# Weight gathers in groups of four, token sums as appended columns, the third chunk on GpSimd, and a raw turn of ctx

### What is the reference?

```python
# dequantisation: w4 is 4 bits of a word, z4 4 bits of a zero word, g_idx[k] the group of row k
W[k, n] = (w4[k, n] - (z4[g_idx[k], n] + 1)) * scales[g_idx[k], n]

def xattn(key, value, query):                # key = value = ctx
    sim = softmax(einsum('ncs,nds->ncd', key, query) * KC ** -0.5, axis=1)
    return einsum('ncd,nds->ncs', sim, value)

def ffn(x):                                  # 512 -> 1376 -> 512
    h = silu(x @ Wg) * (x @ Wu)
    return h @ Wd

x = x + tanh(g_xattn) * xattn(ctx, ctx, layernorm(x))
x = x + tanh(g_ffn) * ffn(layernorm(x))
```

### What was edited?

- Gathers are issued four at a time into a ring of four banks (it was three), after fixed projections. The order `picked` takes gate and up of the second and third chunks of one row tile together, so that a group has four different row places. The first chunk's places are two, so its group of four uses each twice. Projections go by row tile and then by gate and up.
- The sums of tokens over groups are no matmuls of their own any more: 8 columns of one-hots are appended to the first chunk's gate tiles and 10 to the down tiles, and the result is copied, turned and split as before.
- All eight tiles of the third chunk and the last four down tiles (it was the last six) are copied and centred by ScalarE and multiplied by GpSimd.
- Context is turned without its mean taken off; VectorE centres it while copying it out of PSUM, with sums that a matmul spreads over the rows. Everything centred is scaled by 512, and this is taken back later. GpSimd makes the centred context and places the scales in the table to be turned; the down scales are loaded once and not four times. The loads of constants, integers and scales are one. The down one-hots, the unpacking of the first words and the table turns move later.
- The output's right half is finished and stored first; the left half is made and stored in two quarters.

```diff
...
-LAST = 6
+DIRECT = 7
+LATE = 2 * KT + DT - DIRECT
...
+        RING = 4
 
         def acc_bank(c, gu):
-            return (2 * c + gu) % 5
-
-        def last_scale_ps(i):
-            return psum[:, (2, 4)[i % 2]]
+            return (2 * c + gu) % 4
+
+        jobs = [(c, gu, t) for c in range(3) for t in range(KT) for gu in range(2)]
+        GU_JOBS = len(jobs)
+        LATE_JOBS = 2 * 2 * KT
+
+        picked = [(0, gu, t) for t in range(KT) for gu in range(2)] + [(c, gu, t) for t in range(KT) for c in (1, 2) for gu in range(2)] + [
+            (3, 0, i) for i in [*range(DIRECT, DT), *range(DIRECT)]]
 
         def gather_bank(n):
-            return psum[:, 5 + (n + 1) % RING]
-
-
-        jobs = [(c, gu, t) for c in range(3) for gu in range(2) for t in range(KT)]
-        GU_JOBS = len(jobs)
-        RING_JOBS = GU_JOBS + DT - LAST
+            return psum[:, 4 + n % RING]
...
+            sp.dma_start(tables[:, 0:C_COLS + I_COLS + S_COLS], tables_in).then_inc(tables_loaded, 16)
+            sp.dma_start(words[0][:, :, :], words_in[0]).then_inc(words_loaded[0], 16)
+            sp.dma_start(z_words[:, :], zeros_in).then_inc(zeros_loaded, 16)
...
             sp.wait_ge(y_made, 1)
-            sp.dma_start(out[:, 0:HALF], y[:, 0:HALF]).then_inc(stored, 16)
-            sp.wait_ge(stored, 32)
+            sp.dma_start(out[:, HALF:D], y[:, HALF:D]).then_inc(stored, 16)
+            sp.wait_ge(y_made, 3)
+            sp.dma_start(out[:, P:HALF], y[:, P:HALF]).then_inc(stored, 16)
+            sp.wait_ge(stored, 48)
...
+            pool.wait_ge(stats_made, 1)
+            pool.tensor_scalar(ctx_c[:, :], ctx_order[:, :], float(D), ctx_sum, ALU.mult, ALU.add).then_inc(ctx_centred, 1)
...
+            def form_late(n, tile):
+                pool.wait_ge(late_words_centred, n + 1)
+                pool.wait_ge(scales_copied, n + 1)
+                pool.tensor_tensor(tile, late_words[:, n, :], tile, ALU.mult).then_inc(late_formed, 1)
+
+            for t in range(KT):
+                for gu in range(2):
+                    form_late(late_of(2, gu, t), w_gu[2][:, gu, t, :])
+            pool.wait_ge(hot_down_made, 1)
+            pool.tensor_copy(w_down[:, :, D:D + GD], hot_down[:, 0:DT, 0:GD]).then_inc(hot_down_sum_made, 1)
+            for i in range(DIRECT, DT):
+                form_late(late_of(3, 0, i), w_down[:, i, 0:D])
...
-            def place_scales():
-
-                dve.wait_ge(parts_made, 2)
-                dve.wait_ge(turn_cleared, 1)
...
+            def copy_sums():
+                dve.wait_ge(summed, 1)
+                for copy in range(2):
+                    dve.tensor_copy(sums[:, copy * 2 * ROWS:(copy + 1) * 2 * ROWS].rearrange("p (m c g) -> p m c g", m=2, g=GI),
+                                    psum[:, acc_bank(0, 0), SHORT:SHORT + 2 * GI].rearrange("p (m g) -> p m g", m=2).unsqueeze(2).broadcast_to([P, 2, ROWS // GI, GI])).then_inc(sums_copied, 1)
+
+            def copy_down_sums():
+                dve.wait_ge(down_summed, 1)
+                dve.tensor_copy(down_sums[:, :].rearrange("p (c g) -> p c g", g=GD),
+                                down_ps[1][:, HALF:HALF + GD].unsqueeze(1).broadcast_to([P, COMBOS, GD])).then_inc(down_sums_copied, 1)
...
-            ln_stats(0, ctx_order[:, :])
-            dve.wait_ge(moments_made, 1)
-            dve.tensor_scalar(ctx_c[:, :], ctx_order[:, :], moments[:, 0, 0:1], None, ALU.subtract).then_inc(ctx_centred, 1)
+            dve.tensor_reduce(ctx_sum, ctx_order[:, :], AX_X, ALU.add, negate=True).then_inc(stats_made, 1)
             dve.wait_ge(x_order_loaded, 16)
             dve.bn_stats(stats[:, 1, :], x_order[:, :]).then_inc(stats_made, 1)
-            group_step(0)
+            dve.wait_ge(ctx_turned, 1)
+            dve.wait_ge(spread_copied, 1)
+            for half in range(2):
+                dve.scalar_tensor_tensor(out=ctxT[:, 2 * half:2 * half + 2, :], in0=ctxT_ps[:, half * 2 * P:(half + 1) * 2 * P].rearrange("p (t m) -> p t m", t=2),
+                                         scalar=float(D), in1=neg_sums[:, :].unsqueeze(1).broadcast_to([P, 2, P]),
+                                         op0=ALU.mult, op1=ALU.add).then_inc(ctxT_copied, 1)
             dve.wait_ge(stats_made, 2)
             dve.bn_aggr(moments[:, 1, :], stats[:, 1, :]).then_inc(moments_made, 1)
+            dve.wait_ge(moments_made, 1)
+            dve.tensor_scalar(neg_mean, moments[:, 1, 0:1], -1.0, None, ALU.mult).then_inc(neg_mean_made, 1)
+            group_step(0)
+            scale_part(1)
             group_step(1)
-            dve.wait_ge(moments_made, 2)
-            dve.tensor_scalar(neg_mean, moments[:, 1, 0:1], -1.0, None, ALU.mult).then_inc(neg_mean_made, 1)
-            scale_part(1)
+            scale_part(2)
             group_step(2)
-            scale_part(2)
-            one_hots()
-            place_scales()
-            down_one_hots()
 
             dve.wait_ge(scored, 1)
             dve.tensor_reduce(neg_max, score_ps, AX_X, ALU.max, negate=True).then_inc(max_made, 1)
             dve.wait_ge(max_made, 1)
-            dve.wait_ge(pool_ln1, 3)
+            dve.wait_ge(pool_ln1, 2)
             dve.tensor_tensor(exp_bias, neg_max, score_scale, ALU.mult).then_inc(bias_made, 1)
-            unpack(flat(words[0]), words_loaded[0])
+            one_hots()
...
+            for n in range(4):
                 weight(n)
+            down_one_hots()
+            for n in range(4, 8):
+                weight(n)
...
+            def copy_scales(c, gu, t):
+                act.wait_ge(gathered, gather_of(c, gu, t) + 1)
+                to = w_gu[c][:, gu, t, :] if c == 2 else w_down[:, t, 0:D]
+                act.activation(to, gather_bank(gather_of(c, gu, t)), ACT.Copy).then_inc(scales_copied, 1)
+
+            def centre_words(c, gu, t):
+
+                if c == 2:
+                    act.wait_ge(unpacked, 3)
+                    source, byte = words[2][:, gu, :], t
+                else:
                     act.wait_ge(unpacked, 4)
-                act.activation(last_words[:, i, :], down_words[:, slot, :].bitcast(U8).rearrange("p (n t) -> p n t", t=4)[:, :, byte],
-                               ACT.Copy, bias=-CENTRE).then_inc(last_words_centred, 1)
+                    source, byte = down_words[:, DOWN_WORDS[t][0], :], DOWN_WORDS[t][1]
+                act.activation(late_words[:, late_of(c, gu, t), :], source.bitcast(U8).rearrange("p (n t) -> p n t", t=4)[:, :, byte],
+                               ACT.Copy, bias=-CENTRE).then_inc(late_words_centred, 1)
...
-                if n >= RING:
-                    pe.wait_ge(w_formed, n - RING + 1)
...
+                if n >= RING:
+                    before = picked[n - RING]
+                    if is_late(before[0], before[2]):
+                        pe.wait_ge(scales_copied, late_of(*before) + 1)
+                    else:
+                        pe.wait_ge(w_formed, formed_of(*before) + 1)
...
+                if (c, gu) == (0, 0):
+                    mm = pe.matmul(psum[:, acc_bank(c, gu), 0:SHORT + 2 * GI], x2T[:, t, :], w_gu[c][:, gu, t, :], start=(t == 0), stop=(t == KT - 1),
+                                   skip_group_check=True)
+                    if t == KT - 1:
+                        mm.then_inc(summed, 1)
...
-                for t in range(KT):
-                    mm = pe.matmul(sums_ps, hot_sum[:, t, :], x2T[:, t, :], start=(t == 0), stop=(t == KT - 1))
-                mm.then_inc(summed, 1)
+                pe.transpose(sums_ps, sums[:, :], ident[:, :]).then_inc(sums_turned, 1)
...
-            def sum_down(c):
-
-                pe.wait_ge(hiddenT_copied, c + 1)
-                pe.wait_ge(hot_down_sum_made, 2)
-                for i in range(FIRST_DOWN[c], FIRST_DOWN[c] + DOWN_TILES[c]):
-                    mm = pe.matmul(down_sums_ps, hot_down_sum[:, i, :], hiddenT[:, i, :], start=(i == 0), stop=(i == DT - 1))
-                if c == 2:
-                    mm.then_inc(down_summed, 1)
+            def turn_down_sums():
+
+                pe.wait_ge(down_sums_copied, 1)
+                pe.transpose(down_sums_ps, down_sums[:, :], ident[:, :]).then_inc(down_sums_turned, 1)
...
+                    columns = slice(0, HALF) if half == 0 else slice(HALF, D + GD)
+                    mm = pe.matmul(down_ps[half], hiddenT[:, i, :], w_down[:, i, columns], start=(i == 0), stop=(i == DT - 1), skip_group_check=True)
+                    if (i, half) == (DT - 1, 1):
+                        mm.then_inc(down_summed, 1)
...
+            pe.wait_ge(ctx_order_loaded, 16)
+            for t in range(KT):
+                mm = pe.transpose(ctxT_ps[:, t * P:(t + 1) * P], ctx_order[:, t * P:(t + 1) * P], ident[:, :])
+            mm.then_inc(ctx_turned, 1)
+            pe.wait_ge(stats_made, 1)
+            pe.matmul(neg_sums_ps, ctx_sum.broadcast_to([P, P]), ident[:, :], start=True, stop=True).then_inc(sums_spread, 1)
...
-            ahead = GATHERS_BEFORE
```

(140 more changed lines are left out.)

335 lines of the change are left out of this document (151 added, 184 removed).

### What does the profiler show before the change?

How to read it: one execution, slowest core, us unless ns; L and a number is a source line. 1 busy time by engine, 2 the same in 40 slices (tenths; PEclk the granted TensorE clock), 3 DMA queues, 4 the chain that set the end, 5 groups by cost and what they waited for, 6 DMA issues and landing times.

```text
span 65.6 us, 1005 instructions; the slowest of 8 cores (64.3 to 65.6 us)
## 1 busy us (share of the span) xinstructions
PE 58.5 (89%) x263; PEld 30.8 (47%) x263; DVE 38.7 (59%) x76; ACT 18.0 (27%) x33; POOL 18.8 (29%) x46
## 2 busy tenths in 40 slices
PE   0998457899989999999999999999999999999930
PEld 0667345673423642423232222325368788786610
DVE  1038398859898399988588998558404600023220
ACT  2603713870425142230798000000324000300000
POOL 3970286367942000000299990000000000000000
PEclk9999999999999999999999999999999999999999
DMA  0599899971000000000000000000000000000022
GB/s 0 85 297 126 237 294 330 285 290 40 10 5 0 0 0 0 0 0 0 0 5 0 0 0 0 0 10 0 0 0 0 0 0 0 0 0 0 0 80 80
DMA packets 1589, 3.56 MB, mean 54 GB/s; under 512 B 304, under 2 KB 816, under 8 KB 1456
## 3 DMA queue, kind: packets, MB, share of 16 engines
q1 hardware_dynamic: 1440, 3.38, 19.0%
q10 hardware_dynamic: 144, 0.13, 0.6%
HBM read 3.24 MB, written 0.26 MB: 53 GB/s over the span
## 4 chain that ended last, share of the span: by engine, by line
PE 76%; DMA 8%; DVE 4%; issue 4%; SPq 3%; ACT 1%; DVEq 0%; ACTq 0%
PE psum L668 34%; PE psum L719 16%; PE psum L642 9%; DMA scale_parts<-scales_in 8%; PE psum L708 4%; PE psum L637 2%; PE psum L700 2%; PE psum L789 2%; PE psum L793 2%; PE psum L675 1%; PE psum L655 1%; DVE hot_down L369 1%; PE psum L735 1%; PE psum L684 1%; ACT table L560 1%
## 5 line engine op out<-in xcount | busy, mean ns | idle before, releaser
L668 PE MATMUL psum<-w_gu,x2T 128*128 128x512 f32 (+1 forms) x48 | 24.1, 590 | 0.0
L418 DVE SCALAR_TENSOR_TENSOR w_gu<-words,psum 128x512 f32<-128x512 uint8 (+1 forms) x24 | 14.3, 627 | 2.9 <-PE psum L642 2.4
L719 PE MATMUL psum<-w_down,hiddenT 128*128 128x256 f32 x44 | 11.0, 391 | 0.0
L333 POOL TENSOR_TENSOR w_down<-last_words,last_scales 128x512 f32<-128x512 bf16 x6 | 7.0, 1207 | 12.1 <-ACT last_words L571 12.1
L668 PEld LDWEIGHTS psum<-w_gu,x2T 128*128 128x128 f32 x48 | 7.4, 188 | 6.3 <-issue 6.3
L719 PEld LDWEIGHTS psum<-w_down,hiddenT 128*128 128x128 f32 x44 | 7.9, 189 | 1.6 <-issue 0.5
L642 PE MATMUL psum<-table,pick_gu 32*128 32x512 bf16 (+1 forms) x24 | 7.1, 359 | 0.5 <-ACT table L560 0.2
L584 ACT ACTIVATE hiddenT<-psum 128x512 f32<-128x512 f32 (+1 forms) x3 | 1.7, 562 | 18.3 <-PE psum L700 18.3
L642 PEld LDWEIGHTS psum<-table,pick_gu 32*128 32x128 bf16 x24 | 1.7, 91 | 9.9 <-issue 9.6
L690 PE MATMUL psum<-warm 128*128 128x256 bf16 x22 | 4.0, 353 | 1.6 <-DVE warm L474 1.6
L564 ACT ACTIVATE last_scales<-psum 128x512 f32<-128x512 f32 x6 | 3.6, 597 | 6.6 <-PE psum L655 6.6
(11 more groups left out here) (102 smaller groups left out, 63.6 us busy)
## 6 DMA issues: line engine op xcount, KB each, us to landing
words<-words_in SPq DMA_DIRECT2D x2, 512.0 KB, 8.1
down_words<-down_in SPq DMA_DIRECT2D x1, 1024.0 KB, 11.4
words<-words_in SPq DMA_DIRECT2D x1, 352.0 KB, 5.9
ctx_order<-ctx_order_in SPq DMA_DIRECT2D x1, 256.0 KB, 3.2
x_order<-x_order_in SPq DMA_DIRECT2D x1, 256.0 KB, 3.7
out<-y SPq DMA_DIRECT2D x1, 128.0 KB, 1.9
out<-y ACTq DMA_DIRECT2D x1, 128.0 KB, 1.7
scale_parts<-scales_in SPq DMA_DIRECT2D x1, 124.0 KB, 5.1
```

What stands on the lines that cost most here:

```text
L333: pool.tensor_tensor(w_down[:, DT - LAST + i, :], last_words[:, i, :], last_scales[:, i, :], ALU.mult).then_inc(last_formed, 1)
L418: dve.scalar_tensor_tensor(out=tile, in0=source.bitcast(U8).rearrange("p (n t) -> p n t", t=4)[:, :, t], scalar=-CENTRE, in1=scale, op0=AL ...
L668: pe.matmul(psum[:, acc_bank(c, gu), 0:WIDTH[c]], x2T[:, t, :], w_gu[c][:, gu, t, :], start=(t == 0), stop=False)
L719: mm = pe.matmul(down_ps[half], hiddenT[:, i, :], w_down[:, i, half * HALF:(half + 1) * HALF], start=(i == 0), stop=(i == DT - 1))
```

### How long did it take before?

| | us |
|---|---|
| median of 3 runs (lowest to highest) | 67.73 (67.21 to 68.51) |
| the profiled execution, its own time | 67.12 |
| its span, slowest core (all: 64.3 to 65.6) | 65.6 |
| PE busy | 58.5 (89%) |
| DVE busy | 38.7 (59%) |
| ACT busy | 18.0 (27%) |
| POOL busy | 18.8 (29%) |

### What happened to the run time?

New time over old: 0.824, so faster.

| | before | after |
|---|---|---|
| median us (lowest to highest) | 68.12 (67.21 to 68.78), 4 runs | 55.48 (55.36 to 55.99), 4 runs |
| profiled execution, its own time | 67.12 | 55.36 |
| span of its slowest core (all cores) | 65.6 (64.3 to 65.6) | 53.8 (53.1 to 53.8) |
| first projection to last matmul, in the chain | 47.18 | 37.77 |
| first projection starts, slowest core (all cores) | 15.72 (14.26 to 15.72) | 13.36 (12.67 to 13.39) |

The time is 0.824 of the time before, with a 95% interval of 0.813 to 0.834. In some executions, here and in the experiments, single cores had a lower granted clock (0.94 to 0.98) and the time was longer; they are left out of this ratio, which is therefore not the quotient of the two medians, and of the times that the experiments give.

A forecast was written before the change was run, and what follows sets the result against it. TensorE was taken to bound the kernel from its first projection near 15.5 us to its end near 62.9. Minus 2.5, 3.9 and 2.9, plus 1.6, gave minus 7.7: 67.7 becomes 60.0 us, range 57.8 to 62.8.

The forecast's parts named there:

- Start: VectorE's opening before the first projection: probabilities ready near 10.5 us instead of 13.0, minus 2.5 us.
- Gathers: Weight gathers in TensorE's chain, 7.9 us: nine groups of four at an estimated 0.45 us are 4.0, minus 3.9 us.
- Token sums as appended columns: Separate token sums in TensorE's chain, 3.3 us: appended columns and two turns cost an estimated 0.4, minus 2.9 us.
- Waits and tail: Added waits where four banks must be free at once, and an output tail with one more VectorE step: plus 1.6 us.
- GpSimd should not bind: GpSimd's twelve products at 1.21 us, 14.5 us: third chunk's eight end near 35 us, TensorE wants the last near 42.
- The way to the other side: GpSimd three times as long per product beside busy VectorE and ScalarE: third chunk's weights about 54 us, time about 70.

### Why the direction was right and the size was wrong

The forecast was 60.0 us with a range of 57.8 to 62.8. Measured were 55.48, from 68.12: 12.6 us less and not 7.7. Counted on the two profiled executions it is 11.8 (67.12 to 55.36), and that is what the traces can account for.

The main cause of the outcome is that TensorE, which sets the time, has 9.4 us less to do between its first projection (13.4 us) and its last matmul (51.1 us): 47.18 us became 37.77, the same on all eight cores. 6.5 of it come from the gathers (4.7 their own time, 1.9 the projections behind them), 3.6 from the token sums as appended columns (3.1 and 0.5), and 0.7 go back to table turns and zero products that moved in. The other 2.4 us are the earlier start.

**Start, forecast -2.5.** Right: -2.4 on the slowest core, -2.0 on average. VectorE reached the maximum of the scores at 8.57 us and not 10.91, because placing and one-hots no longer stand ahead of it and the tables are smaller. With VectorE's old order put back the kernel took 56.8 us and the maximum came at 9.84, so the order gives 1.3 us; that the rest comes from shorter instructions is read from their busy times, and no run takes it, or the uncentred turn of context, apart.

**Gathers, forecast -3.9.** The mechanism was right and the term too small. A group of four was estimated at 0.45 us and is 0.33 us for 512 columns at four places (0.57 once) and 0.40 for the first chunk's, whose places are used twice, although the trace of the kernel before already had two gathers from different places in 0.39 together, and the gathers' share of the chain was read in whole per cents (7.9 us; it was 8.3 with the three ahead of the first projection). The gathers alone gave -5.0, those ahead of the first projection included. With all gathers at one place of the array a group costs 0.96 us and the kernel 60.25 us, so the places are the cause of this saving.

**The step that failed most: a gather was priced by its own rows.** The prediction took a gather to cost what its own row in the chain says. But each gather or group of bf16 gathers also makes the float32 projection behind it 0.2 us longer (1.06 us and not 0.86), a cost that stands in the projection's row and under its name. In the kernel before 19 of the 24 projections stood behind gathers or a product with the zero table, in the changed kernel 9, and the 24 took 1.9 us less, which the forecast didn't have. With the groups of four split into pairs, which puts six more projections behind gathers, the projections grew by 1.17 us (0.2 each), and the kernel took 58.89 us. Why the projection takes longer there stays open. It could have been read before the run: in the chain of the kernel before, product after product behind a gather took 1.05 or 1.06 us between 30 and 42 us, and two without a break between them 1.91.

**Token sums as appended columns, forecast -2.9.** The matmuls that went away were 3.7 us and two turns of 0.57 replace them: -3.1. The down projections, broken less often, gave 0.5 more. With most of the sums left out of the kernel before, its stretch fell by 3.53 us and no wait took their place.

**Waits and tail, forecast +1.6.** A precaution without a row: 1.6 us for banks that come free late and for a longer tail. Within the stretch TensorE waited once, 0.2 us for the copied token sums; the tail is 2.67 us against 2.70. What did come in was 0.7 us of moved work. This term was 0.9 too large.

**GpSimd should not bind.** Right: its products took 1.26 and 1.13 us, the last of the third chunk was done by 35 us, and TensorE never waited for one. What the forecast didn't say is that the move is needed: with the third chunk's weights formed by VectorE again the kernel took 59.9 us. The way to the other side, GpSimd's products three times as long beside a busy VectorE, did not come.

The errors add up: the projections behind gathers 1.9, gathers 1.1, sums 0.7, the allowance 0.9, less 0.4 for an opening counted slightly too large and in part in both terms; 4.2 us against the 4.1 between -7.7 and -11.8.

### What carries over to other kernels?

- Where one engine is busy from end to end, its time can be added up, but a short instruction is to be priced with what it does to the next one. Compare the same product behind its like and behind something else, in the trace at hand, before counting how many short ones go away.
- Matmuls of 32 rows belong side by side in groups at different row places, ordered so that each group has four. Then check that each bank is free when its gather comes, since a late one stops TensorE's whole queue and the gathers behind it no longer run beside the first.
- Columns appended to a float32 product that is there anyway replace a pass of their own at hardly any cost: 360 columns took 0.60 us and 352 took 0.59, and 3.7 us of sums became two turns of 0.57 together.

### What did the runs show of the hardware?

- Four gathers of 32 rows and 512 columns: 0.33 us in the chain at four row places, 0.96 at one. One alone or two at different places cost 0.32, as much as four.
- A float32 product of 512 columns takes 0.86 us behind its like, 1.06 behind bf16 matmuls of 32 rows (gathers, products with the zero table) and 0.91 behind bf16 turns of 128 rows.
- A wait of TensorE can cost more than its own length: after stops of 0.85 and 0.23 us, with 2.94 of 4 us busy, the granted clock of one core was 0.68 in the next 4 us, and two projections took 3.23 us, not 1.98. Part of that window ran at 1.2 GHz. It need not: on another core of the same execution, with the same stops and 2.72 of 4 us busy, the clock stayed at 1.00.
- Small copies of VectorE varied with what GpSimd did: the two copies into the table's short columns took 0.66 us in the kernel before, 0.58 of it in the one that ran while GpSimd copied into the same tile, and 0.26 us with that copy of GpSimd moved behind them. The Trainium skill, page "GPSIMD Engine Reference", section "1. Specifications", says that the two engines share their SBUF interfaces; the runs agree with it but were not made to test it.
